# Layer norm, gates and choice of experts of tiles 0 to 9 inside the last attention head, with the last tile routed as a second step

**Trace summary.** How to read it: one execution, slowest core, us unless ns; L and a number is a source line. 1 busy time by engine, 2 the same in 40 slices (tenths; PEclk the granted TensorE clock), 3 DMA queues, 4 the chain that set the end, 5 groups by cost and what they waited for, 6 DMA issues and landing times.

```text
span 1084.3 us, 24135 instructions
## 1 busy us (share of the span) xinstructions
PE 1029.4 (95%) x9630; PEld 822.3 (76%) x9630; DVE 679.6 (63%) x1229; ACT 446.9 (41%) x689; POOL 325.6 (30%) x226
## 2 busy tenths in 40 slices
PE   5998999999999999999999999999999964999996
PEld 5765886688678867886797769777977744899995
DVE  6899547654765576557645764576456675666664
ACT  5453335333443343335334442443344471344442
POOL 0000064206321632253225222522230002354553
PEclk9998999999999999999999999999999975999998
DMA  9664727672776277638663774477546599744552
GB/s 351 232 106 91 148 82 146 133 150 79 148 145 136 79 162 132 135 99 153 137 123 110 136 151 107 123 134 139 122 135 117 104 326 302 205 80 75 75 75 31
DMA packets 303244, 149.39 MB, mean 138 GB/s; under 512 B 272320, under 2 KB 292022, under 8 KB 301984
## 3 DMA queue, kind: packets, MB, share of 16 engines
q1 hardware_dynamic: 292960, 123.46, 51.1%
q0 software_dynamic: 10176, 24.39, 9.2%
HBM read 56.96 MB, written 23.61 MB: 74 GB/s over the span
## 4 chain that ended last, share of the span: by engine, by line
PE 75%; DMA 13%; DVE 6%; issue 5%; ACT 0%; POOLq 0%; POOL 0%; SPq 0%; DVEq 0%
PE ps L1088 46%; PE ps L1174 18%; DMA out_dram<-arena 12%; PE ps L1178 9%; DVE arena L759 1%; DVE arena L769 1%; DMA arena<-yn_rows_dram,arena 1%; DVE arena L805 1%; DVE arena L820 1%; DVE arena L803 0%; DMA arena<-in_x_dram 0%; DMA arena<-arena 0%; PE ps L1096 0%; ACT arena L573 0%; PE ps L1253 0%
## 5 line engine op out<-in xcount | busy, mean ns | idle before, releaser
L1088 PE MATMUL ps<-arena 128*128 128x169 f16 (+7 forms) x6570 | 709.7, 269 | 21.4 <-DMA arena<-arena 11.5
L1088 PEld LDWEIGHTS ps<-arena 128*128 128x128 f16 (+1 forms) x6570 | 529.0, 99 | 186.6 <-issue 19.3
L1174 PE MATMUL ps<-arena 128*128 128x256 f16 (+1 forms) x1936 | 225.9, 273 | 0.4 <-DMA arena<-arena 0.4
L591 ACT ACTIVATE arena<-arena,shift 128x1354 f32<-128x1354 f32 x88 | 125.4, 1425 | 236.9 <-DVE arena L782 207.6
L1174 PEld LDWEIGHTS ps<-arena 128*128 128x128 f16 (+1 forms) x1936 | 189.0, 98 | 26.0 <-issue 0.6
L769 DVE CUSTOM_DVE_ANT_0 arena<-ps,arena 128x1354 f32<-128x1354 f32 x88 | 137.7, 1565 | 97.2 <-PE ps L1088 62.8
L573 ACT ACTIVATE arena<-ps 128x676 f16<-128x676 f32 (+5 forms) x139 | 102.7, 744 | 198.9 <-PE ps L1088 197.5
L494 POOL TENSOR_TENSOR arena<-arena,wscale 128x1024 f32<-128x1024 f32 x32 | 60.8, 1901 | 410.6 <-DMA arena<-in_L_ffn_W_dram 333.8
L782 DVE TENSOR_TENSOR arena<-arena 128x1354 f16<-128x1354 f32 x88 | 151.3, 1719 | 48.0 <-DMA arena<-arena 31.8
L820 DVE SCALAR_TENSOR_TENSOR arena<-ps,arena 128x678 f16<-128x678 f32 (+3 forms) x120 | 108.7, 915 | 107.8 <-ACT arena L573 107.7
L573 ACT ACTIVATE arena<-arena 128x1354 f16<-128x1354 f32 (+4 forms) x120 | 138.9, 1163 | 70.9 <-DMA arena<-arena 63.9
(11 more groups left out here) (131 smaller groups left out, 316.8 us busy)
## 6 DMA issues: line engine op xcount, KB each, us to landing
arena<-in_L_ffn_W_dram SPq DMA_DIRECT2D x32, 512.0 KB, 4.4
w_split_dram<-arena POOLq DMA_DIRECT2D x32, 512.0 KB, 5.0
arena<-w_split_dram SPq DMA_DIRECT2D x8, 2048.0 KB, 10.2
arena<-in_adj_dram SPq DMA_DIRECT2D x1, 4062.0 KB, 17.1
arena<-arena SPq DMA_TRANSPOSE x205, 3.7
arena<-in_L_gnn_Wk_dram SPq DMA_DIRECT2D x4, 512.0 KB, 6.9
arena<-in_L_gnn_Wq_dram SPq DMA_DIRECT2D x4, 512.0 KB, 10.0
arena<-in_L_gnn_Wv_dram SPq DMA_DIRECT2D x4, 512.0 KB, 13.1
```

Of the source, the lines that this page charges most:

```text
L591: A.activation(prob[:, 0:N], logits, ACT.Exp, bias=shift[:], scale=1.0 / HALF, accum_out=col(sums, t)).then_inc(s["exp_done"], 1)
L1088: last = M.matmul(dst, lhs(a), rhs(b), start=start and n == 0, stop=stop and n == 2)
L1174: last = M.matmul(out_ps, probT[0:k, i % 2, 0, c * P:(c + 1) * P], vo[0:k, b, c, :], start=c == 0 and b == 0, stop=False)
```

**Timings so far.**

| | value |
|---|---|
| time, median of 3 (lowest, highest) | 1086.86 us (1085.87, 1089.49) |
| profiled execution: time, span | 1086.13 us, 1084.3 us |
| mean granted TensorE clock | 0.977 of full speed |
| PE busy | 1029.4 us (95%) |
| DVE busy | 679.6 us (63%) |
| ACT busy | 446.9 us (41%) |
| POOL busy | 325.6 us (30%) |
| chain that ended last, by engine | PE 75%, DMA 13%, DVE 6%, issue 5% |

**Reference program.**

```python
# attention, per head: softmax(q k^T / 16 + 2 adj, masked where adj == 0) v, heads joined, @ Wout
x = x + _L0_gnn_ref(_layernorm(x), adj, adj, Wq, Wk, Wv, Wout)
y = _layernorm(x)
gate_logits = y @ Wg + bg
gate_top_k, gate_idx = top_k(gate_logits, 2)
gate_scores = softmax(gate_top_k)
h = gelu(y @ W1[e] + b1[e]); expert_out = h @ W2[e] + b2[e]
out = x + y + sum_k gate_scores[k] * expert_out[gate_idx[k]]
```

**Modification.** The memory map of the expert stage is laid out anew: the expert weights begin at byte 36,864 of the arena and meet the adjacency bias, which attention tile after tile sets free; small rings (4 tiles of split rows, 4 of transposed rows, 2 of normalised rows) replace buffers for all 11 tiles. With it:

- Expert weights 0, 1 and 2 are loaded inside the last head, 3 after its last logits, 4 after the row stores, 5 after the base store.
- Tiles 0 to 5 are normalised inside the last head, in two batches of three. Their `1/sqrt` is a power on GpSimd and a Newton step on VectorE. ScalarE scales them (twice: in 32 bits and as the high half), VectorE subtracts, SP stores them and transposes them by DMA, and TensorE multiplies them with the gate weights.
- Tiles 6 to 9 are normalised after the last scores, with the square root of ScalarE, and transposed on TensorE after the last `attend`. Tile 10 follows alone. Ranks are computed for tiles 0 to 9 (`rank`) and for the last tile with the totals (`rank_last`).
- The slot is no longer split by integer casts and masks, but by adding a large constant; `block_id` is computed on VectorE; the base rows (`row_base`) are scaled and stored earlier.
- Blocks 0 and 1 of the expert stage are transposed on TensorE and copied by VectorE (`x_parts`) in place of the DMA transposes.

```diff
-            expert_in(0)
             for t in range(T):
                 turn(h, t)
+                if t == 0:
+                    sp.wait_ge(s["logits_done"], T * h + 1)
+                    expert_in(0)
...
+                if t == 4:
+                    sp.wait_ge(s["logits_done"], T * h + frees(1))
+                    expert_in(1)
+                if t == 7:
+                    for k in range(3):
+                        row_out(k)
+                        row_turn(k)
+                    sp.wait_ge(s["logits_done"], T * h + frees(2))
+                    expert_in(2)
+                if t == 9:
+                    for k in range(3, EARLY):
+                        row_out(k)
+                        row_turn(k)
+            sp.wait_ge(s["logits_done"], T * H)
+            expert_in(3)
+            for k in range(EARLY, T):
+                row_out(k)
             experts_in(range(3))
-            for e in range(3, 5):
-                expert_in(e)
+            expert_in(4)
```

```diff
 # ScalarE, last head, after probs(h, t) and probs_hi(h, t)
+                    if last and t == 7:
+                        for k in range(3):
+                            row_scaled(k)
+                            row_hi(k)
+                    if last and t == 8:
+                        for k in range(3):
+                            row_base(k, 1)
+                    if last and t == 9:
+                        for k in range(3, EARLY):
+                            row_scaled(k)
+                            row_hi(k)
```

```diff
 # VectorE, step t of a head: row_logits(t), row_shift(t), probs_lo(t - 1), then
+                    if last and t in (6, 9):
+                        row_vars("2", t - 6, t - 3, EPS * S_ACC * S_ACC)
+                    if last and t in (7, 10):
+                        row_lo(3 * (t // 3) - 6)
+                        row_lo(3 * (t // 3) - 5)
...
                         gather_rows(h, t - LAG)
                         if last:
                             stats2(t - LAG)
+                    if last and t in (6, 9):
+                        n = t // 3 - 1
+                        ln_newton(n, 3 * n - 3, 3 * n)
+                        ln_bias(n, 3 * n - 3, 3 * n)
+                        ln_base(n, 3 * n - 3, 3 * n)
+                    if last and t in (7, 10):
+                        row_lo(3 * (t // 3) - 4)
```

```diff
 # VectorE, row_lo
+            def row_lo(t):
+
+                dve.wait_ge(s["ynsp_hi"], t + 1)
+                if t < EARLY:
+                    dve.wait_ge(s["yn_early"], t + 1)
+                else:
+                    dve.wait_ge(s["yn_late"], t - EARLY + 1)
+                V.tensor_tensor(ynsp[:, t % YR_IN, 1, :], yn[:, t % 2, :], ynsp[:, t % YR_IN, 0, :], ALU.subtract).then_inc(s["ynsp_lo"], 1)
```

```diff
 # TensorE
+                    if t == 9 and h == H - 1:
+                        pe.wait_ge(s["wg_lo"], 1)
+                        for k in range(3):
+                            gates(k)
...
-            for t in range(T - LAG, T):
-                attend(H - 1, t)
+            attend(H - 1, T - 3)
+            for t in range(3, EARLY):
+                gates(t)
+            attend(H - 1, T - 2)
+            attend(H - 1, T - 1)
+
+            row_T(6)
+            row_T(7)
+            row_T(8)
+            row_T(9)
+            for t in range(EARLY, T - 1):
+                gates(t)
+            row_T(10)
+            gates(10)
...
             e = experts_of(M, 0)
+            block_T(0)
             block_H(0, e[0], 0, first=True)
+            block_T(1)
```

More of the change, by code:

```diff
@@ L69 @@
 MASKED = -1.0e6
+FLOOR = 1.5 * 2.0 ** 30
+EARLY = 6
+YR_IN = 4
 class Map:
@@ L120, in build @@
         rstd = sb("rstd", [P, T], F32)
+        rbias = sb("rbias", [P, T], F32)
+        rhalf = sb("rhalf", [P, 3], F32)
         base_scale = sb("base_scale", [P, T], F32)
@@ L257, in build @@
         w_loaded = [sem(f"w_loaded{c}") for c in range(12)]
+        yn_out = [sem(f"yn_out{r}") for r in range(YR_IN)]
+        y_turned = [sem(f"y_turned{r}") for r in range(YR_IN)]
         x_in = [sem(f"x_in{r}") for r in range(XR)]
@@ L533, in _ @@
                              pattern=[[1, P]], channel_multiplier=-1).then_inc(s["route_consts"], 1)
-            pool.wait_ge(s["route_consts"], 7)
+            pool.wait_ge(s["route_consts"], 8)
             gp.tensor_tensor(ids[:, 0:T], ids[:, 0:T], rowok[:, :, 0], ALU.mult).then_inc(s["route_consts"], 1)
[L537 to L540, removed]
+            for n, (a, b) in enumerate(((0, 3), (3, EARLY))):
+                pool.wait_ge(s["var2_done"], n + 1)
+                gp.tensor_tensor(rstd[:, a:b], std[:, a:b], minus_half[:, 0:b - a], ALU.pow).then_inc(s["guess2_done"], 1)
             def gather(j):
@@ L549, in _ @@
             pool.wait_ge(s["token_ready"], 1)
-            pool.wait_ge(s["yn_stored"], 48)
-            pool.wait_ge(s["gate_done"], 1)
+            for r in range(YR_IN):
+                pool.wait_ge(yn_out[r], 16 * (len(range(r, T, YR_IN)) + (r == 0)))
             for j in range(XR):
@@ L647, in _ @@
             head(H - 1, last=True)
[L649 to L657, removed]
-                    copy(ynT[:, t - 2, :, :, :].rearrange("p s f n -> p (s f n)"), ynT_ps[(t - 2) % 4], 1.0).then_inc(s["ynT_ready"], 1)
+            A.activation(act_dummy[:, 1:2], zero[:], ACT.Sqrt)
+            for t in range(3, EARLY):
+                row_base(t, 2)
+            root(3, EARLY, 9)
+            for t in range(EARLY, 9):
+                row_hi(t)
+            root(4, 9, 10)
+            row_hi(9)
+            for t in range(EARLY, 9):
+                row_base(t, 3)
+            row_T_out(6)
+            row_T_out(7)
+            root(5, 10, 11)
+            row_T_out(8)
+            row_T_out(9)
+            row_hi(10)
+            row_base(9, 4)
+            row_T_out(10)
+            row_base(10, 5)
             A.activation(act_dummy[:, 1:2], zero[:], ACT.Exp)
@@ L662, in _ @@
             A.activation(act_dummy[:, 2:3], zero[:], ACT.Gelu)
-            act.wait_ge(s["base_scale_ready"], 1)
-            act.wait_ge(s["base_bias_ready"], 1)
-            for t in range(T):
-                A.activation(acc[:, t, :], acc[:, t, :], ACT.Identity, bias=col(base_bias, t), scale=col(base_scale, t)).then_inc(s["base_ready"], 1)
             def gelu(j, e):
@@ new lines, in top_two @@
+            def top_two(g):
+                a, b, bank = GLOG[g]
+                dve.wait_ge(s["gates_done"], b)
+                V.scalar_tensor_tensor(glog[:, a:b, :], glog_ps(a, b, bank), 1.0 / (S_X * S_W), bgbc.unsqueeze(1).to_broadcast([P, b - a, E]),
+                                       ALU.mult, ALU.add).then_inc(s["glog_ready"], 1)
+                dve.wait_ge(s["glog_ready"], g + 1)
+                for t in range(a, b):
+                    V.max(top8[:, t, :], glog[:, t, :]).then_inc(s["top8_ready"], 1)
+                dve.wait_ge(s["top8_ready"], b)
+                for t in range(a, b):
+                    V.max_index(idx8[:, t, :], top8[:, t, :], glog[:, t, :]).then_inc(s["idx_ready"], 1)
@@ new lines, in choose @@
+            def choose(n, a, b):
+                dve.wait_ge(s["idx_ready"], b)
+                V.tensor_copy(idxf[:, a:b, :], idx8[:, a:b, :]).then_inc(s["idxf_ready"], 1)
+                dve.wait_ge(s["route_consts"], 9)
+                dve.wait_ge(s["idxf_ready"], n)
+                for k in range(2):
+                    V.tensor_tensor(one[:, k, a:b, :], iota_f[:, 0:E].unsqueeze(1).to_broadcast([P, b - a, E]),
+                                    idxf[:, a:b, k:k + 1].to_broadcast([P, b - a, E]), ALU.is_equal).then_inc(s["onehot_ready"], 1)
+                dve.wait_ge(s["onehot_ready"], 2 * n)
+                V.tensor_tensor(chosen[:, a:b, :], one[:, 0, a:b, :], one[:, 1, a:b, :], ALU.add).then_inc(s["chosen_ready"], 1)
@@ L816, in group, with rows_hot @@
+            def rows_hot(n, k, a, b):
+                dve.wait_ge(s["neg_row_ready"], n)
+                for t in range(a, b):
+                    V.tensor_scalar(row_hot[:, k, t, :], iota_n, neg_row[:, k, t:t + 1], None, ALU.is_equal).then_inc(s["row_hot_ready"], 1)
             def group(h, k):
@@ L931, in _ @@
-            dve.wait_ge(s["route_consts"], 8)
-            dve.wait_ge(s["idxf_ready"], 1)
-            for k in range(2):
-                V.tensor_tensor(one[:, k, :, :], iota_f[:, 0:E].unsqueeze(1).to_broadcast([P, T, E]),
-                                idxf[:, :, k:k + 1].to_broadcast([P, T, E]), ALU.is_equal).then_inc(s["onehot_ready"], 1)
-            dve.wait_ge(s["onehot_ready"], 2)
-            V.tensor_tensor(chosen[:, 0:T, :], one[:, 0, :, :], one[:, 1, :, :], ALU.add).then_inc(s["chosen_ready"], 1)
@@ L948, in _ @@
-            dve.wait_ge(s["ends_ready"], 1)
-            V.tensor_tensor(base, ends, padf, ALU.subtract).then_inc(s["base_e_ready"], 1)
-            dve.wait_ge(s["base_e_ready"], 1)
```

(59 more changed lines are left out.)

383 lines of the change are left out of this document (221 added, 162 removed).

**Outcome.** The kernel now needs 1.6% more time.

| | before | after |
|---|---|---|
| time, median | 1086.39 us | 1104.74 us |
| lowest to highest | 1085.87 to 1089.49 | 1103.16 to 1105.46 |
| profiled execution: time, span | 1086.13, 1084.3 us | 1105.07, 1103.3 us |
| mean granted TensorE clock | 0.977 | 0.974 |
| PE busy | 1029.4 us | 1033.6 us |

The ratio of after to before is 1.0155, with a 95% interval of 1.0133 to 1.0178: the change makes the kernel slower by 1.6% (the two medians of the table alone divide to 1.017, inside that interval). The forecast was 1082.8 us and the range ended at 1089.

What follows compares the result with a forecast made beforehand. The prediction took TensorE to bound the heads, and a serial stretch of 35.6 us behind attention to set the end. Savings of 9.5 us less costs of 5.5 gave 4 us less, 1082.8 us, range 1076 to 1089.

Steps and rivals of the forecast that it cites:

- two savings behind attention: Between the end of attention and the first expert block: 4.5 us up to `token`, 5 us after it, together 9.5 us.
- two costs inside the last head: In the last head: about 3.5 us of TensorE's time through VectorE's wait, perhaps 2 us through SP's queue, together 5.5 us.
- left 20 of 24.6 us: End of attention to `token`: gates and choice of ten tiles leave, `block_id` moves to VectorE, so 4.5 us go.
- left 6 of 11.0: `token` to the first block: weights and base rows move ahead, TensorE turns block 0, so 5 us go.
- VectorE as the last to come: Ahead of the first block VectorE ends last; with one more copy some 6 us are left after `token`.
- VectorE's wait for ScalarE's rows: Step 7 of the last head: `row_lo(0)` waits, the `acc` addition behind it ends near 851, TensorE loses about 3.5 us.
- SP's queue, sized at 2 us: Last head: row stores, row transposes and a weight load ahead of the turns of tiles 8 and 10, perhaps 2 us more.
- The way to slower that the prediction named: Turns queue behind weight loads, the last `attend` ends 11 us or more later, about 1089 us; chance of slower 0.11.

**Why the prediction was wrong.**

The prediction summed two savings behind attention (4.5 and 5 us) and two costs inside the last head (3.5 us for VectorE, 2 us for SP's queue), for 4 us less than before, 1082.8 us. Measured were 1104.74 us against 1086.39, ratio 1.0155 (1.0133 to 1.0178). Of the savings 7.5 us came; the costs were 23.7 us instead of 5.5.

**The main cause.** The work on the rows of tiles 0 to 5 was put into the in-order queues of SP, TensorE and VectorE, ahead of steps of a ring that the last head turns: the probabilities of a tile are turned by a DMA transpose (a "turn"), ScalarE copies the next tile's into the place that comes free, that one is turned, and so on, with two buffers of turned probabilities. An "attend" multiplies one tile's turned probabilities with the values. From the start of attend 5 (that of tile 5) to the end of attention the last head took 53.0 us instead of 29.2. Then two weight loads were moved back behind the last turn, the gate multiplications and the choice of experts behind attend 10, and the row stores and row transposes one turn later on SP, with the rest of the rows' work left where it was. With that the stretch took 34.7 us: 18.3 of the 23.7 us came back. SP's part alone, added to the kernel before as six stores and six transposes of stale data, made the stretch 6.8 us longer and the kernel slower by 0.8% (ratio 1.006 to 1.0095). In the kernel with the moves the time as a whole did not come back (1101.18 us), because what was moved out stood behind attention instead: from the end of attention to the first expert block it took 43.7 us, against 28.1 in the changed kernel and 35.6 before.

**The savings behind attention.** From the end of attention to the list of slots (`token`) the prediction left 20 of 24.6 us; measured were 20.1. From there to the first block it left 6 of 11.0; measured were 7.9. It named VectorE as the last to come, but VectorE's copy was done 1.4 us ahead of the first use of the gathered rows. The gather ended last: issued at 922.3, used at 928.6 us, while in the kernel before it showed 5.8 us, with DMA engines that were busier. Emptier DMA engines (share 0.72 against 1.02) did not make it quicker. Of the 9.5 us forecast 7.5 came.

**VectorE's wait for ScalarE's rows: nearly the right size, by luck.** The prediction put 3.5 us of TensorE's time on the low halves of the rows, which VectorE makes ahead of an addition to `acc`. The trace shows 3.0 us of wait for that addition, ahead of attend 6. But the forecast set the addition of tile 4, ending near 851 us, against the attend of the next tile, attend 5, which started at 847.6. An attend waits for the addition of the tile two before it. Here that is attend 6, which in the kernel before started later than 851:

```profile
854.64 2.57 PE L1174 MATMUL ps<-arena 128*128 128x256 f16 x22
```

So by the prediction's own times the order would have cost TensorE nothing here. The wait arose because ScalarE's copy of tile 7, ahead of the rows, ended at 855.7 instead of 848.8 us, as the turns were already late behind a weight load. With two weight loads moved back the addition ended at 851.4 us and attend 6 did not wait. With the addition put first, as the only edit, the wait vanished too, but 9.6 us of waiting stood at the next place in TensorE's queue, and the stretch was no shorter (53.7 us). What VectorE's own wait did cost lies elsewhere. It was 5.0 us long:

```profile
856.73 0.42 DVE L940 TENSOR_TENSOR arena<-arena 128x256 f16<-128x256 f32 x1 [4.96 <-ACT arena L672]
```

Behind it stood the low half of tile 7, whose turn went out 11.4 us later than before (862.96 against 851.60; its high half had gone out 5.5 us late). That consequence the prediction missed.

**The step that failed: SP's queue, sized at 2 us.** The prediction saw row stores, row transposes and a load stand ahead of the turns of tiles 8 and 10. The stores and transposes alone cost 6.8 us of the stretch when they were added to the kernel before, more than three times the term. In the changed kernel one such batch took 6.1 us of issue. Each late turn makes the ScalarE copy and the turn of the next tile late, so that the high turns of tiles 8, 9 and 10 went out 13.9, 17.3 and 21.3 us later than before, where tile 7's had been 5.5 us late.

Two more terms stood at nothing. TensorE's gate multiplications stand ahead of the scores of tile 10 and of attend 9; TensorE waited there 6.7 and 6.6 us, 13.2 together, for row transposes, and the multiplications took 1.8 us. And TensorE's granted clock, 1.00 in this stretch before, was 0.84 and 0.86 over the two windows after. Behind TensorE's waits it fell for a time to the lower of its two levels (1.2 GHz; 0.50 from 860 to 862 us), and the high half of an attend took 4.24 and 4.76 us instead of 2.57. That came to 5.9 us. With the 3.0 us ahead of attend 6 these make 23.9 us, for 23.7 measured.

**No single queue place is the cause.** Moving the gate multiplications alone behind the attends brought nothing (53.3 us; 1110.43 us for the kernel, slower still), as the attends then waited 5.3 and 5.7 us for their turns. Moving the two loads alone brought 5.8 us, and took 6.1 back behind attention. Moving both brought 10.3 us. Taking away one wait let another, in the queue of the same or another engine, take its place.

**The way to slower that the prediction named** was that the turns queue behind the weight loads, with the last attend 11 us later and a time of 1089 us. The outcome lay on that side, but the loads were the smaller part. Two loads of the same size behind the turns of tiles 4 and 7 in the kernel before cost 1.8 us of the stretch and no time that can be measured (ratio 1.0011, 0.9996 to 1.0026). In the changed kernel, together with the load of weight 0 and the rows in the same queue, they cost 5.8 us: less slack was left. There the turn behind the load of weight 2 took 4.18 us to issue instead of 1.38, and ScalarE's wait for it was 10.5 us:

```profile
880.29 1.33 ACT L623 ACTIVATE arena<-arena 128x1354 f16<-128x1354 f32 x1 [10.54 <-DMA arena<-arena]
```

The Trainium skill, "DMA: Bandwidth & Descriptors", section "Queues, rings and completion order", says that on each DMA engine the descriptors of one issuing engine's queue are consumed in ring order. The trace agrees: behind the load ScalarE's copy could start only 9.1 us after that turn's issue began, while turns took 3.7 us to land in the median. The same page, section "Issuing engines are not separate DMA queues", calls the issue time that a second issuing engine would save "usually small relative to the DMA itself". Here it was not small where it counted: 6.1 us of issue for six transfers of 128x512 and one small one. Whether an issue from another engine would have spared the ring was not tried.

**What stays open.** 5.4 of the 23.7 us remained in the kernel with the moves. There one batch of rows still stood on SP between the turns of tiles 8 and 9. Attend 9 waited 2.7 us for the turn behind it and then ran 1.6 us slower, and attend 7 waited 1.4 us for an addition to `acc`; these three make 5.7 us, where the kernel before had a wait of 0.4 us. So most of the rest is SP's queue again, though no run took that batch away. ScalarE does 12 row activations of 0.5 us each inside the ring, and waits there 2.3 us for a row store; no run took that apart either. Nor did any take the load of weight 0 out of the last head.

**What to carry to other kernels.**

Before work is moved into a stage that looks as if it had idle time, look for the ring that sets the stage's pace and for the slack of each step in it; work that stands in an in-order queue ahead of a step of the ring costs its own time plus whatever it waits for, and the next tiles inherit it. Such a term can't be priced step by step and summed: follow one tile through all the queues, with the new work in them, to the tile after the last. A cheap run shows part of it beforehand: add only the new issues, with data of no use, to the kernel as it is (here 1095.09 against 1086.82 us), and see how much slack there was. It showed 6.8 of the 23.7 us; two loads added alone showed 1.8. Kinds of new work that share one slack have to be added together.

**What the runs showed of the hardware that was not expected.**

- Issue time on SP: a DMA transpose of 128x512 at 16 bits held the queue for 1.19 us and a store of the same rows for 0.58, so the pair for one tile mostly cost about 1.8 us of SP. Single ones took up to 2.77 us (transpose) and 1.35 us (store). Behind a 2 MB load the turn of a tile's probabilities (1.38 us otherwise) held the queue for up to 4.64 us.
- The indirect gather of one block took 5.8 us from issue to landing with the DMA engines at a share of 1.02, and 6.3 us to its first use with a share of 0.72.
- The same 22 comparisons of 128x128 at 16 bits took 4.64 us before and 3.66 us after. Before, GpSimd was at work for 1.6 us beside them (the `block_id` products), after, VectorE was alone; no run took the two apart.
